# A skipped TensorE path, looped on the engine in place of being written out four times

### What is the reference?

```python
def _multihot_emb(idx_int, W):
    x = idx_int.astype(jnp.float32)
    emb = jnp.einsum('bv,ev->be', x, W)
    return emb / jnp.sum(x, axis=1, keepdims=True)
rate_emb = emb_rate[rate_idx]
genre_emb = _multihot_emb(genre_idx, W_genre)           # 2048 x 25
director_emb = _multihot_emb(director_idx, W_director)  # 2048 x 2186
actors_emb = _multihot_emb(actors_idx, W_actor)         # 2048 x 8030
feats = jnp.concatenate((rate_emb, genre_emb, director_emb, actors_emb), axis=1)
return jnp.einsum('bf,ef->be', feats, W_lin) + b_lin
```

### What does the change do?

In TensorE's part of the second path, the loop over the four quarters, which Python unrolled into four copies of the instructions, becomes a loop that the engine runs with a register. The body is the same. Its shorter loops over slabs (`pe.Fori(0, 2)` and `pe.Fori(3, SLABS)`) were loops on the engine before.

```diff
             with pe.If(pe.value_load(wide[0:1, 0:1], min_val=0, max_val=1) == 1):
                 pe.wait_ge(wide_fixed, 2)
-                for q in range(NQ):
+                with pe.Fori(0, NQ) as q:
 
                     pe.wait_ge(wide_tail_conv, q + 1)
                     wide_mm(dir_sl, wide_w_fixed[0:DIR_TAIL, W_DIRTAIL], wide_tail, True)
```

### Where does the old version spend its time?

The page is one execution under the profiler, slowest core; times in us unless marked ns, Lnnn a source line. Parts: engine busy times, 40 slices in busy tenths (PEclk is TensorE's granted clock), DMA queues, the critical chain, the costliest instruction groups (busy, mean ns, idle before and its releaser), DMA issues.

```text
span 225.4 us, 2288 instructions
## 1 busy us (share of the span) xinstructions
PE 174.0 (77%) x869; PEld 89.1 (40%) x884; DVE 141.0 (63%) x102; ACT 24.3 (11%) x35; POOL 81.0 (36%) x99
## 2 busy tenths in 40 slices
PE   0000039999999899999989999999689978999620
PEld 0000004444664544466436443664254423764310
DVE  3429999999994399445915844577554445575530
ACT  2348010300000103000010210000100300000130
POOL 8999999998313113131120313111110000000000
PEclk9999999999999999999999999999979999999975
DMA  6999999999999999999999999999999999999000
GB/s 178 357 255 213 212 215 213 212 215 214 212 216 214 214 218 216 214 211 215 214 211 217 221 212 212 215 213 213 214 213 221 214 212 213 215 212 209 12 23 3
DMA packets 12582, 45.66 MB, mean 203 GB/s; under 512 B 1420, under 2 KB 1932, under 8 KB 12438
## 3 DMA queue, kind: packets, MB, share of 16 engines
q0 software_dynamic: 11552, 41.99, 92.8%
q1 hardware_dynamic: 1020, 3.53, 4.6%
HBM read 86.97 MB, written 0.52 MB: 388 GB/s over the span
## 4 chain that ended last, share of the span: by engine, by line
DMA 45%; PE 38%; DVE 9%; issue 3%; ACT 1%; SPq 0%; POOL 0%; DVEq 0%; ACTq 0%; POOLq 0%
DMA ring<-x_stream 39%; PE act_sl L424 12%; PE act_hm L423 12%; DMA w<-w_all 5%; DVE products L321 4%; PE dir_sl L424 4%; PE dir_hm L423 4%; PE lin L442 3%; DVE w_parts L314 3%; PE lin L444 2%; DVE seen L352 1%; ACT ring L291 1%; PE lin L479 1%; DVE products L366 1%; DVE seen L371 1%
## 5 line engine op out<-in xcount | busy, mean ns | idle before, releaser
L352 DVE TENSOR_TENSOR seen<-seen,ring 128x2048 uint32<-128x2048 uint32 x40 | 98.9, 2472 | 41.6 <-DMA ring<-x_stream 40.0
L423 PE MATMUL act_hm<-ring,w_parts 128*128 128x512 bf16 x242 | 91.8, 379 | 4.6 <-DMA ring<-x_stream 4.4
L424 PE MATMUL act_sl<-ring,w_parts 128*128 128x512 bf16 x250 | 94.8, 379 | 0.5
L216 POOL DMA_DIRECT2D ring<-x_stream x80 | 42.5, 551 | 82.5 <-PE act_sl L424 47.8
L423 PEld LDWEIGHTS act_hm<-ring,w_parts 128*128 128x128 bf16 x252 | 25.1, 99 | 37.2 <-DMA ring<-x_stream 9.7
L424 PEld LDWEIGHTS act_sl<-ring,w_parts 128*128 128x128 bf16 x252 | 24.7, 98 | 27.5
L424 PE MATMUL dir_sl<-ring,w_parts 128*128 128x512 bf16 x68 | 27.4, 403 | 0.4 <-issue 0.4
L423 PE MATMUL dir_hm<-ring,w_parts 128*128 128x512 bf16 x65 | 26.3, 404 | 0.0
L442 PE MATMUL lin<-small_sb,products 128*128 128x65 f32 x96 | 18.6, 276 | 4.3 <-DVE products L366 4.3
L411 PE MATMUL dir_hm<-tail_bf,w_parts 10*128 10x512 bf16 x4 | 1.8, 440 | 24.6 <-DVE small_sb L328 24.6
L444 PE MATMUL lin<-small_sb,products 128*128 128x64 f32 x96 | 18.5, 274 | 0.0
(11 more groups left out here) (47 smaller groups left out, 90.8 us busy)
## 6 DMA issues: line engine op xcount, KB each, us to landing
ring<-x_stream POOLq DMA_DIRECT2D x80, 512.0 KB, 35.4
w<-w_all SPq DMA_DIRECT2D x1, 2016.0 KB, 12.3
w<-w_all SPq DMA_DIRECT2D x1, 608.0 KB, 4.6
out<-out_sb SPq DMA_DIRECT2D x4, 128.0 KB, 6.9
small_sb<-small SPq DMA_DIRECT2D x1, 260.5 KB, 5.3
rate_i<-rate SPq DMA_DIRECT2D x1, 48.0 KB
tail_bf<-x_dirtail POOLq DMA_DIRECT2D x1, 40.0 KB, 12.1
```

Of the source, the lines that this page charges most:

```text
L216: nc.gpsimd.dma_start(x_bf[:, n % RING, h * HALF * COLS:(h + 1) * HALF * COLS], x_stream[n, h]).then_inc(landed[n % RING][h], 16)
L352: nc.vector.tensor_tensor(seen[:, :, :].rearrange("p h w -> p (h w)"), seen[:, :, :].rearrange("p h w -> p (h w)"), x_bf[:, s, :].bitcast( ...
L423: nc.tensor.matmul(hm[:, :], w_hm, chunk(s, j), start=start, stop=False, skip_group_check=True)
L424: return nc.tensor.matmul(sl[:, :], w_sl, chunk(s, j), start=start, stop=False, skip_group_check=True)
```

### How long did it take before?

| what | value |
|---|---|
| time, median of 3 | 226.78 us |
| the profiled execution's own time | 227.28 us |
| its span in the trace | 225.4 us |
| PE (TensorE matmul) busy | 174.0 us, 77% |
| DVE (VectorE) busy | 141.0 us, 63% |
| chain that ended last, DMA | 45% |
| chain that ended last, PE | 38% |
| last matmul of the linear layer ends | 215.3 us |
| instruction DMA, both queues | 10 packets, 0.15 MB |

### Did it help?

The edit saved 1.4% of the run time.

The kernel takes 223.52 us (median of 4 runs, 223.43 to 223.73) where the kernel before took 226.66 us (226.27 to 227.05): a ratio of 0.9863, interval 0.9843 to 0.9882, or 3.1 us less. The profiled execution took 223.73 us (227.28 before) with a span of 221.9 us (225.4 before), 3.5 us less.

A forecast was written before the change was run, and what follows sets the result against it. The prediction took a serial tail behind the flag, not TensorE's rate, to bound the kernel: 226.78 us less 1.8 us for a program fetch gives 225.0 us, range 224.2 to 226.8 us.

The forecast's parts named there:

- everything up to the flag (220.19 us) stays: Before the flag: the skipped path never runs normally, so no matmul, wait or data transfer changes and the first 220.19 us stay.
- a fetch of a piece of program behind TensorE's jump: In the quiet tail behind the flag: the lone 16 KB packet at 222.5 to 223.0 us is program fetched after TensorE's jump.
- the price of the fetch at 1.8 us: Behind the flag: of 2.6 us from 220.19 to about 222.75 us, some 1.8 us would go if the fetch falls away.
- 0.6 to 0.8 us for reading the flag and jumping: Behind the flag: the estimated part of the 2.6 us that remains without the fetch.
- the 2.4 us behind the packet: End of the span, behind the fetch: 2.4 us that were said to stay after the change.
- The shorter distance as the reason: TensorE's jump over the skipped path: cut to about a quarter, its target may be already at hand, saving some 1.8 us.
- the fetch belongs to another engine: Quiet tail: the packet is not TensorE's, so time stays at 226.8 us; chance of same 0.19, shared with a missing jump.
- the shorter jump misses still: TensorE's jump: the target still needs a fetch, so time stays at 226.8 us; chance of same 0.19, shared with another engine's fetch.
- The way to slower: Closing code: the shorter program puts it across a piece boundary, a second fetch of up to 2.3 us, 229.1 us; chance slower 0.06.

### Why was the prediction wrong in its size and right in its mechanism?

**The stretch and the cause: right.** The forecast said that the changed code never runs, that everything up to the flag (220.19 us) stays, and that what can change is a fetch of a piece of program behind TensorE's jump. After the change the flag came at 220.49 us, no earlier, and the stretch from the flag to the end of the span fell from 5.2 to 1.4 us, with the lone 16 KB transfer gone. The main cause of the 3.1 us is that the jump over the skipped path no longer makes TensorE wait for a piece of its program: the record of the branch that tests the flag lasts 3.95 us before the change and 0.25 us after it, and the branches of the other engines there stay at 0.05 to 0.06 us. It was isolated: with the quarters still looped, but 512 instructions that are never executed added to the skipped path, the kernel took 227.01 us against 226.89 us for the kernel before, the stretch was 5.2 us again, the branch 3.87 us, and the transfer was back. With the same 512 executed at the start instead, the stretch was 1.5 us and silent and the branch 0.24 us (that kernel's total says nothing, as the added instructions delayed the stream).

The Trainium skill (Runtime: NRT & Kernel Launch, section Instruction fetch mechanics) says that program is refilled in blocks of 16 KiB, 256 instructions, and that a taken branch to a target outside the window of fetched program has to fetch the target's piece before it can go on. The runs agree: packets of 16.4 KB, two more of them for 512 more instructions executed (7 to 9), and a packet in the quiet tail in each run in which the time was lost.

**The size: the step that failed.** The forecast put the price of the fetch at 1.8 us: 2.6 us from the flag until the packet had been moved, less 0.6 to 0.8 us for reading the flag and jumping, and it kept all of the 2.4 us behind the packet as the program's own end. This gave 225.0 us, and a range whose lower end, 224.2 us, lies above the measured 223.52 us. Measured, the flag, the jump and the end together take only 1.4 us. Hence the fetch cost 5.2 - 1.4 = 3.8 us in the profiled executions, 3.7 us of it in the branch. The step that failed is the 2.4 us kept as the program's end: in the kernel before, the branch went on to 221.1 + 3.9 = 225.0 us, so some 2.0 of those 2.4 us (from 223.0 us) were still the wait, and behind the branch only 0.3 to 0.4 us are left in either kernel. The packet's record had ended at 223.6 us: that a packet has been moved is not the moment at which the engine goes on. The smaller term was off the other way: no run had shown the 0.6 to 0.8 us for reading the flag and jumping, and after the change they took 221.64 - 220.49 = 1.15 us. The last 0.25 us of the half microsecond with the packet stood in neither term. A second far jump behind the first added 4.7 us to the kernel before, which also rules out 1.8 us for a far jump. Of the 3.8 us in the traces 3.1 us appear between the medians: the flag came 0.3 us later in the profile after, and the profiled execution before was 0.6 us above its median, that of after 0.2 us above its own.

**The shorter distance as the reason: too simple.** The forecast reasoned that a jump of a quarter of the length would find its target at hand. With the quarters' body written out twice in a loop of two rounds, so a jump of half the length, the time was 223.61 us, as good as with one copy; but with these two copies and 128 semaphore increments executed far earlier, in time in which TensorE was idle, it was 226.80 us, with the packet back, a stretch of 4.8 us and a branch of 3.49 us. The length of that jump was the same. So the place of the target among the fetched pieces decides; that a shorter jump makes it likelier to lie in one of them is argued. That the changed kernel's target did lie in one was therefore partly luck: the forecast set it as a condition and had no row for the place.

**The rivals.** That the fetch belongs to another engine, or that the shorter jump misses still (226.8 us), did not come true; the runs that moved the time changed TensorE's program alone. The way to slower, an additional fetch by a shifted boundary (229.1 us), did not occur in this program, though the shift by 128 instructions shows that a boundary can take the gain back. No run tried three copies, and the changed kernel itself was shifted only by 512 instructions, two whole pieces, so how much room its jump has is open.

### What carries over to other kernels?

Code that is never run can cost time where an engine jumps over it on the path that sets the end: look for a silent stretch with one 16 KB packet in it, and make the skipped path short, by loops on the engine, or see to it that the closing code lies in a piece already fetched. Such a gain hangs on the place of the target, and code added much earlier can undo it. Price a stall by the record of the branch (3.95 us here, 0.25 us without the stall) or by the same stretch without it, and not by the transfer that is seen inside it; with two of it in a row the second came out dearer (4.5 against 3.8 us).

### What did the runs show of the hardware that was not expected?

- Increments of semaphores on TensorE, one behind the other, started 154 ns apart on average: 512 of them between 1.6 and 80.2 us. They were no cheap filler: 128 of them took until 21 us of a start in which TensorE waits until 32 us.
- Skipped instructions cost next to nothing by their number: two copies of the path took 223.61 us and one 223.52 us, while half a packet of shift cost 3.2 us (226.80 against 223.61 us).
- A second far jump right behind the first cost 4.7 us and brought two packets 0.2 us apart, where a single far jump has one inside the span. The first jump's branch lasted 3.59 us and the second's 4.77 us. A single far jump has a second packet as well, 0.7 us behind the end of its branch and past the span's end, so the earlier of the two fits a follow-up of the first jump. Whether TensorE waited for both, no run here shows.
- At each far jump a 16 KB packet started 0.9 to 1.6 us behind the start of the branch, and the branch went on for 2.3 to 3.8 us more, though the packet's own record lasts 0.9 to 1.8 us.
